# Boundary rows of a stencil computed ahead of the loop, and two coefficient sums made by accumulating transfers

### What is the reference?

```python
# stencil, one-sided differences in the first and last row and column
gradv_Af = _grad(A0 * f, rows) + _grad(A1 * f, columns)
gradvv_Bf = _grad2(B0 * f, rows) + _grad2(B1 * f, columns) \
          + _grad(_grad(B2 * f, columns), rows) + _grad(_grad(B2 * f, rows), columns)
h = maximum(f + (-gradv_Af + gradvv_Bf * 0.5) * dt, 0)
# adapter and layer norm
t = gelu(h @ down_W.T + down_b)
t = t @ expert_W[id].T + expert_b[id] + domain_emb[id]
y = t @ up_W.T + up_b + h
out = (y - mean(y)) / sqrt(var(y) + 1e-5) * gamma + beta
```

### What was edited?

The first and last row of every grid are computed whole in the prologue: the steps on VectorE give `picks` times `dt` and a finished `a`, TensorE multiplies and transposes them into `x_ps`, and ScalarE clips them into `rowsT`. In the loop the two matmuls per half on `ghosts` are gone; ScalarE writes columns 1 to 510 of `xT` from `x_ps` and, in one more small instruction per grid, columns 0 and 511 from `rowsT`. `c_xp` and `c_xm` are no longer zeroed in their border rows. `B1` is added to `c_ym` and to the second half of `c_c` by transfers from SBUF to SBUF that GpSimd issues. For grid 0 and `h == 0` VectorE forms `V` in PSUM, after `Z`, and the column grid is made right behind it. ScalarE scales grid 1 after it has taken two chunks of grid 0, no longer before.

```diff
-            def add_b1(h):
-                pool.tensor_tensor(out=c_c[:, :, H * h:H * h + H], in0=c_c[:, :, H * h:H * h + H], in1=B1s[:, :, H * h:H * h + H], op=ALU.add).then_inc(s["cc_sum"], 1)
-            pool.wait_ge(s["coef_ready"], 3)
+            pool.wait_ge(s["coef_ready"], 2)
             pool.wait_ge(grid_in["B1"], 16)
-            add_b1(0)
+            pool.tensor_tensor(out=c_c[:, :, 0:H], in0=c_c[:, :, 0:H], in1=B1s[:, :, 0:H], op=ALU.add).then_inc(s["cc_sum"], 1)
...
-                pool.wait_ge(s["ghosts_ready"], 1)
+                pool.wait_ge(s["border_done"], 1)
...
                 pool.tensor_tensor(out=D[:, 0, :, 1:H], in0=Z[:, :, 2:H + 1], in1=Z[:, :, 0:H - 1], op=ALU.subtract).then_inc(s["d_done"], 1)
+                pool.dma_start(c_c[:, :, H:DD], B1s[:, :, H:DD], accum_op=ALU.add).then_inc(s["cc_in"], 16)
                 pool.wait_ge(s["w_ready"], 1)
                 pool.tensor_tensor(out=C[:, 0, :, :], in0=f[:, 0, :, 0:H], in1=W[:, :, :], op=ALU.mult).then_inc(s["c_done"], 1)
-                add_b1(1)
-                pool.wait_ge(s["coef_ready"], 5)
+                pool.wait_ge(s["coef_ready"], 3)
+                pool.wait_ge(s["yghost_ready"], 2)
+                pool.dma_start(c_ym[:, :, :].rearrange("p t d -> p (t d)"), B1s.rearrange("p t d -> p (t d)"), accum_op=ALU.add).then_inc(s["cym_in"], 16)
...
-                        pool.wait_ge(s["cym_sum"], 1)
+                        pool.wait_ge(s["cym_in"], 16)
...
+            for n, grid in enumerate((A_grid[1], B_grid[1])):
+                act.dma_start(grid_rows[96 + 2 * n:98 + 2 * n, :], grid[0:S:S - 1, :]).then_inc(s["rows_in"], 16)
...
                 if isinstance(b, int) and b == 0:
                     if h:
-                        act.wait_ge(s["xp_done"], 1)
-                        act.wait_ge(s["xm_done"], 1)
-                        act.wait_ge(s["z_done"], 1)
+                        act.wait_ge(s["uv_done"], 1)
...
-                    act.wait_ge(s["cc_sum"], h + 1)
+                    act.wait_ge(*((s["cc_sum"], 1), (s["cc_in"], 16))[h])
...
             scale_half(0, 0, 1)
+            act.wait_ge(s["rows_ps"], 1)
+            act.activation(rowsT[:, :, :, :].rearrange("p c a b -> p (c a b)"), x_ps[1][:, 0:CB * 2 * NB], ACT.Relu).then_inc(s["rowsT_ready"], 1)
...
                 if not known(b):
-                    scale_half(1, 1, 0)
-                    scale_by_dt(1, 1)
                     act.wait_ge(comb_stored[3], 16)
                 for c in range(CB):
                     act.wait_ge(s["x_ready"], b * CB + (c + 1))
-                    act.activation(xT[:, c, :], x_ps[(c + k) % 2][:, :], ACT.Relu).then_inc(s["x_taken"], 1)
+                    act.activation(xT[:, c, 1:S - 1], x_ps[(c + k) % 2][:, 1:S - 1], ACT.Relu).then_inc(s["x_taken"], 1)
+                    if c == 0:
+                        mine = rowsT[:, :, :, b:b + 1] if isinstance(b, int) else rowsT[:, :, :, bass.ds(b, 1)]
+                        act.activation(xT[:, :, 0:S:S - 1], mine.rearrange("p c a b -> p c (a b)"), ACT.Copy).then_inc(s["ends_set"], 1)
                     if c == 1:
                         if not last:
-                            if known(b):
-                                scale_half(b + 1, 1 - k, 0)
-                                scale_by_dt(b + 1, 1 - k)
+                            scale_half(b + 1, 1 - k, 0)
+                            scale_by_dt(b + 1, 1 - k)
                             centre_weights(b + 1, 1 - k, 0)
                         if known(b):
                             statistics((b - 1) * 2, (2 * (k - 1)) % 4)
@@ -534,6 +540,7 @@
...
                     act.wait_ge(s["x_taken"], b * CB + CB)
+                    act.wait_ge(s["ends_set"], b + 1)
...
+            def border_rows():
+                pe.wait_ge(s["cq_read"], 1)
+                pe.wait_ge(s["border_done"], 1)
+                for c in range(CB):
+                    out = x_ps[1][:, c * 2 * NB:c * 2 * NB + 2 * NB]
+                    pe.matmul(out, ra0[:, 0, c * P:c * P + P], picks[:, :], start=True, stop=False)
+                    last = pe.matmul(out, own_f[:, c * P:c * P + P], ident[0:2 * NB, 0:2 * NB], start=False, stop=True)
+                last.then_inc(s["rows_ps"], 1)
...
-                pe.wait_ge(s["cf_read"], 1)
+                pe.wait_ge(s["rowsT_ready"], 1)
...
-                    pick = picks[:, 0:NB + 1:NB]
-                    pe.matmul(x_ps[c][:, 0:S:S - 1], ghosts[:, c * P:c * P + P], pick, start=False, stop=False, skip_group_check=True)
...
-                    pick = picks[:, :].rearrange("p (s b) -> p b s", b=NB)[:, bass.ds(b, 1), :].rearrange("p a s -> p (a s)")
-                    pe.matmul(bank[:, 0:S:S - 1], ghosts[:, cols], pick, start=False, stop=False, skip_group_check=True)
...
+                step(dve.tensor_tensor(out=both, in0=q, in1=z, op=ALU.subtract))
+                step(dve.tensor_tensor(out=z_terms[:, 2, :], in0=q, in1=z, op=ALU.add))
...
-                        step(dve.scalar_tensor_tensor(out=e, in0=z[:, end[n]:end[n] + 1], scalar=-end[3] * EDGE[n], in1=e, op0=ALU.mult, op1=ALU.add))
+                step(dve.tensor_tensor(out=a[:, 0:DD - 1], in0=a[:, 0:DD - 1], in1=both[:, 1:DD], op=ALU.add))
...
-                step(dve.tensor_tensor(out=total, in0=a, in1=d, op=ALU.add))
+                step(dve.tensor_tensor(out=a[:, 1:DD], in0=a[:, 1:DD], in1=z_terms[:, 2, 0:DD - 1], op=ALU.add))
...
+                dve.wait_ge(s["dt2_in"], 64)
+                dve.wait_ge(s["picks_ready"], 1)
+                step(dve.tensor_scalar(picks[:, :], picks[:, :], dt2[:, :], None, ALU.mult))
                 settle()
-                dve.wait_ge(s["dt2_in"], 64)
-                dve.tensor_scalar(ghosts[:, :], total, dt2[:, :], None, ALU.mult).then_inc(s["ghosts_ready"], 1)
+                ends = a[:, 0:DD:DD - 1]
+                dve.tensor_tensor(out=ends, in0=ends, in1=end_sum[:, :], op=ALU.add).then_inc(s["border_done"], 1)
...
-                dve.wait_ge(s["coef_ready"], 1)
-                dve.memset(c_xp[0:1, 0, :], 0.0).then_inc(s["coef_ready"], 1)
             def minus_grid():
                 dve.tensor_tensor(out=c_xm[:, :, :], in0=c_c[:, :, :], in1=c_xm[:, :, :], op=ALU.add).then_inc(s["coef_ready"], 1)
-                dve.wait_ge(s["coef_ready"], 3)
-                dve.wait_ge(s["picks_ready"], 2)
-                dve.tensor_scalar(c_xm[:, T - 1, :], c_xm[:, T - 1, :], mask[:, :], None, ALU.mult).then_inc(s["coef_ready"], 1)
...
-                dve.wait_ge(s["coef_ready"], 5)
-                add_b1(0)
...
                 dve.tensor_tensor(out=U[:, 0, :, :], in0=u_ps[:, :, :], in1=c_xp[:, :, 0:H], op=ALU.mult).then_inc(s["xp_done"], 1)
-                dve.tensor_tensor(out=V[:, 0, :, :], in0=u_ps[:, :, :], in1=c_xm[:, :, 0:H], op=ALU.mult).then_inc(s["xm_done"], 1)
                 dve.wait_ge(s["z_ready"], 1)
                 dve.tensor_tensor(out=Z[:, :, 0:H], in0=u_ps[:, :, :], in1=c_z[:, :, 0:H], op=ALU.mult).then_inc(s["z_done"], 1)
                 dve.wait_ge(s["u_ready"], 1)
                 dve.wait_ge(s["edge_ready"], 1)
                 dve.tensor_tensor(out=edge_part[:, 0, 1, :, :], in0=u[:, 0, :, 0:4], in1=c_edges[:, 0, 1, :, :], op=ALU.mult).then_inc(s["de_ready"], 1)
                 dve.wait_ge(s["de_ready"], 1)
                 dve.tensor_reduce(D[:, 0, :, 0:1], edge_part[:, 0, 1, :, :], AX.X, ALU.add).then_inc(s["edge_done"], 1)
+                dve.wait_ge(s["z_done"], 1)
+                dve.tensor_tensor(out=u_ps[:, :, :], in0=u_ps[:, :, :], in1=c_xm[:, :, 0:H], op=ALU.mult).then_inc(s["xm_done"], 1)
                 dve.wait_ge(s["d_done"], 1)
                 dve.wait_ge(s["edge_done"], 1)
                 dve.wait_ge(s["xm_done"], 1)
-                dve.tensor_tensor(out=V[:, 0, :, :], in0=V[:, 0, :, :], in1=D[:, 0, :, :], op=ALU.subtract).then_inc(s["uv_done"], 1)
+                dve.tensor_tensor(out=V[:, 0, :, :], in0=u_ps[:, :, :], in1=D[:, 0, :, :], op=ALU.subtract).then_inc(s["uv_done"], 1)
+                column_grid()
                 dve.wait_ge(s["u_ps_ready"], 2)
                 dve.wait_ge(s["z_ready"], 2)
                 dve.tensor_tensor(out=Z[:, :, H:DD], in0=u_ps[:, :, :], in1=c_z[:, :, H:DD], op=ALU.mult).then_inc(s["z_done"], 1)
                 dve.tensor_tensor(out=U[:, 1, :, :], in0=u_ps[:, :, :], in1=c_xp[:, :, H:DD], op=ALU.mult).then_inc(s["xp_done"], 1)
-                column_grid()
                 dve.wait_ge(s["yghost_ready"], 3)
...
-                dve.wait_ge(s["cym_sum"], 1)
+                dve.wait_ge(s["cym_in"], 16)
                 dve.tensor_tensor(out=Ym[:, 0, :, 1:H], in0=u[:, 0, :, 0:H - 1], in1=c_ym[:, :, 0:H - 1], op=ALU.mult).then_inc(s["ym_done"], 1)
-                add_b1(1)
-                dve.wait_ge(s["cym_sum"], 2)
                 dve.tensor_tensor(out=Ym[:, 1, :, 1:H], in0=u_ps[:, :, 0:H - 1], in1=c_ym[:, :, H:DD - 1], op=ALU.mult).then_inc(s["ym_done"], 1)
```

(76 more changed lines are left out.)

### Where does the old version spend its time?

One profiled execution on the slowest core, in us unless ns is written; L12 is line 12 of the kernel. 1 busy time (PEld: TensorE's weight loads), 2 busy tenths in 40 slices (PEclk: granted clock), 3 DMA queues, 4 the chain that ended last, 5 costly groups with the idle time before them and its releaser, 6 DMA issues.

```text
span 641.8 us, 12776 instructions
## 1 busy us (share of the span) xinstructions
PE 611.0 (95%) x3907; PEld 463.4 (72%) x3907; DVE 595.0 (93%) x779; ACT 541.9 (84%) x991; POOL 562.7 (88%) x493
## 2 busy tenths in 40 slices
PE   2995999999999999999999999999999999999994
PEld 1454877777778777787778777787778777787782
DVE  7896799999999999999999999999999999999975
ACT  0764998888899998888899988888899988888874
POOL 2377799999999999999999999999999999999951
PEclk9997999999999999999999999999999999999998
DMA  8978367666666777666666777666666776666452
GB/s 270 332 287 207 99 181 210 159 194 183 174 176 189 207 213 195 170 192 180 173 180 188 208 213 193 171 192 177 174 182 187 213 213 188 175 189 178 89 182 98
DMA packets 33903, 121.65 MB, mean 190 GB/s; under 512 B 3663, under 2 KB 5766, under 8 KB 29150
## 3 DMA queue, kind: packets, MB, share of 16 engines
q1 hardware_dynamic: 24208, 87.80, 36.4%
q0 software_dynamic: 9264, 33.05, 29.9%
q10 hardware_dynamic: 414, 0.59, 0.3%
HBM read 50.09 MB, written 38.31 MB: 138 GB/s over the span
## 4 chain that ended last, share of the span: by engine, by line
POOL 57%; issue 20%; PE 13%; DVE 4%; ACT 2%; DMA 1%; POOLq 1%; ACTq 0%; DVEq 0%
POOL YmDYp L369 19%; POOL C L362 10%; POOL YmDYp L343 8%; POOL YmDYp L345 8%; PE x_ps L645 6%; POOL U L352 4%; POOL var_eps L374 3%; PE x_ps L689 3%; POOL rstd L376 2%; PE y_ps L679 2%; DMA YmDYp<-in_L_cond_B_grid_dram 1%; PE y_ps L681 1%; POOL YmDYp L359 1%; POOL Z L338 1%; DVE c_ym L805 1%
## 5 line engine op out<-in xcount | busy, mean ns | idle before, releaser
L362 POOL TENSOR_TENSOR C<-f,W 128x1024 f32<-128x1024 f32 x63 | 159.4, 2529 | 4.9 <-ACT W L441 0.8
L369 POOL TENSOR_TENSOR YmDYp<-u,c_yp 128x1020 f32<-128x1020 f32 (+1 forms) x63 | 149.4, 2372 | 0.0
L645 PE MATMUL x_ps<-wide,YmDYp 128*128 128x128 f32 x1008 | 141.4, 272 | 6.8 <-ACT xT L518 6.7
L645 PEld LDWEIGHTS x_ps<-wide,YmDYp 128*128 128x128 f32 x1008 | 117.1, 141 | 23.6 <-issue 23.3
L679 PE MATMUL y_ps<-comb,hT 128*128 128x512 f32 x256 | 131.0, 593 | 0.8 <-ACT hT L541 0.8
L689 PE MATMUL x_ps<-xT,downT 128*128 128x512 f32 x256 | 115.2, 593 | 0.7 <-ACT xT L518 0.7
L681 PEld LDWEIGHTS y_ps<-wide,xbT 128*128 128x128 f32 x512 | 64.0, 140 | 67.5 <-issue 67.5
L431 ACT ACTIVATE u_ps<-f,dt_u 128x1024 f32<-128x1024 f32 x64 | 71.4, 1116 | 45.5 <-DVE V L917 38.1
L941 DVE SCALAR_TENSOR_TENSOR y_ps<-y_ps,neg_mean,gamma 128x512 f32<-128x512 f32 x128 | 90.2, 751 | 4.6 <-ACT spent L499 4.6
L957 DVE SCALAR_TENSOR_TENSOR g<-y_ps,rstd,beta 128x512 f32<-128x512 f32 x128 | 89.7, 742 | 1.6 <-POOL rstd L376 1.3
L899 DVE TENSOR_TENSOR Z<-u_ps,c_z 128x1024 f32<-128x1024 f32 x62 | 75.9, 1225 | 14.8 <-ACT u_ps L431 13.0
(11 more groups left out here) (141 smaller groups left out, 1093.2 us busy)
## 6 DMA issues: line engine op xcount, KB each, us to landing
f<-in_x_dram SPq DMA_DIRECT2D x32, 1024.0 KB, 4.9
out_dram<-g SPq DMA_DIRECT2D x64, 512.0 KB, 2.7
U<-YmDYp POOLq DMA_DIRECT2D x63, 512.0 KB, 5.0
comb<-comb_dram SPq DMA_DIRECT2D x32, 258.0 KB, 4.3
comb_dram<-staged SPq DMA_DIRECT2D x1, 1032.0 KB, 4.4
c_c<-in_L_cond_B_grid_dram SPq DMA_DIRECT2D x1, 1024.0 KB, 5.0
c_xm<-in_L_cond_A_grid_dram SPq DMA_DIRECT2D x1, 1024.0 KB, 9.6
g<-in_L_cond_B_grid_dram SPq DMA_DIRECT2D x1, 1024.0 KB, 14.6
```

The costliest lines, as they stand in the source:

```text
L362: pool.tensor_tensor(out=C[:, h, :, :], in0=f[:, k, :, J], in1=W[:, :, :], op=ALU.mult).then_inc(s["c_done"], 1)
L369: pool.tensor_tensor(out=Yp[:, h, :, 0:n], in0=u[:, k, :, lo:lo + n], in1=c_yp[:, :, lo:lo + n], op=ALU.mult).then_inc(s["y_done"], 1)
L645: return pe.matmul(bank[:, t_out * P:t_out * P + P], term, place, start=start, stop=stop, is_transpose=True, skip_group_check=True)
```

### What were the times without the change?

| what | before |
|---|---|
| median of three runs (lowest to highest) | 643.93 us (643.62 to 643.97) |
| the profiled execution: its own time, its span | 643.67 us, 641.8 us |
| TensorE (matmul) busy | 611.0 us, 95% |
| VectorE busy | 595.0 us, 93% |
| ScalarE busy | 541.9 us, 84% |
| GpSimd busy | 562.7 us, 88% |
| granted TensorE clock, mean | 0.991 |
| chain that ended last, shares | GpSimd 57%, issue 20%, TensorE 13%, VectorE 4%, ScalarE 2% |
| start of GpSimd's L343 at grids 4 and 5 of the trace (130.15 and 148.22 us) | 18.07 us apart |
| 120 to 600 us, view of waits: ScalarE at L541 for the down projection (26 times), at L431 for VectorE's `V` (26 times) | 8.1 us, 34.1 us |

### What was expected?

The prediction took GpSimd alone to bound the kernel from about 112 us, TensorE being full by chance. Loop end 0.4, VectorE 0.5 and ScalarE's order 3.7 sum to 4.6 us: 643.9 to 639.3 us, range 636.0 to 643.2.

### What happened to the run time?

Run time stayed within half a per cent, down by 0.45%.

The changed kernel takes 641.45 us (median of nine runs, 639.16 to 643.96) against 644.07 us for the kernel before on the same chip (643.62 to 644.55): ratio 0.9955, 95% interval 0.994 to 0.997. That is about 2.6 us faster.

The account below looks back on a forecast made before the run.

Parts of the forecast that it names:

- GpSimd stands behind nobody in the loop: Loop from about 112 us: GpSimd idles only 0.0 and 3.4 us before its large groups over 53 rounds; no gain per grid.
- It frees TensorE to wait for `Yp`: Loop: without row matmuls TensorE saves 0.6 us of 18.07 per grid and waits for Yp instead, with GpSimd unchanged.
- The 0.6 us: TensorE in the loop: row matmuls cost about 0.15 us each, four to a grid, 0.6 us of 18.07.
- 0.4 us at the end: End of the loop: the row matmuls' removal gains only about 0.4 us there.
- The start gains 0.5 us on VectorE and 3.7 us through ScalarE's order: Start: work leaving VectorE gains 0.5 us; xT before grid 1's scaling mostly removes GpSimd's waits, 3.7 us.
- The transfer of 1 MB: Start: Ym waits for it; 8 to 10 us, issued near 37.5 us, landing near 46.5 us.
- `V` took 3.36 us against 1.2: Start, VectorE: V of grid 0 took 3.36 us against 1.2 for others of its size; this leaves VectorE.
- The strongest way to be slower: Loop: an extra ScalarE instruction, some 0.2 us, may lengthen 28 grids; with a late transfer 646 us; slower 0.12.

### Why the time fell where the prediction did not look

The forecast was 639.3 us in a range of 636.0 to 643.2; 641.45 us lies inside, and faster was right. That it lies inside is luck in part, since two errors went opposite ways: the start, which was to give 4.2 us, lost 0.34 us by grid 5, and the loop, which was to give nothing, gave 2.24 us.

- *GpSimd stands behind nobody in the loop, so the row matmuls that TensorE saves are worth nothing there.* This step failed. It rested on idle times before two groups of large instructions on GpSimd, and the wait lay before a small instruction, `Z`, that was not looked at. Before the change, GpSimd's first instruction of each grid, `Z`, followed the end of ScalarE's `u` by 0.24 to 0.27 us in each of 26 grids, and GpSimd lost 0.072 us per grid there. TensorE was full not by chance but as the engine that set the pace: it was busy for 451.84 of 451.84 us, 25 periods of 18.07 us. **The main cause of the gain is TensorE's loop without the row matmuls:** the period fell from 18.074 to 17.986 us, 2.2 us over 25 grids. With equally large matmuls put back into the changed kernel, the period was 18.072 us and the time 644.17 us (1.0007 of the kernel before, interval 0.9991 to 1.0023). With the row matmuls left out of the kernel before and nothing else changed, the period was 17.991 us and the time 641.30 us (0.9948 of the kernel before, interval 0.9935 to 0.9961).
- *It frees TensorE to wait for `Yp`.* Right for most of the saving, which was put too high: TensorE's busy time fell by 0.46 us per grid and not by 0.6 us, of which 0.09 us shortened the period and 0.37 us became idle time. TensorE now spends 10.5 us in 26 waits for GpSimd's `Yp`, and GpSimd's own 17.99 us is the next limit. The 0.6 us came from four matmuls per grid at 0.15 us, but the 214 records of 0.15 us are eight per grid, two for each matmul, so that figure was not what they cost TensorE.
- *0.4 us at the end.* Right, at 0.3 us: the stretch behind GpSimd's last `Yp` fell from 25.8 to 25.5 us, and was 25.8 us again with the matmuls put back.
- *The start gains 0.5 us on VectorE and 3.7 us through ScalarE's order.* Both terms were too large, and together they came to a loss of 0.34 us at grid 5. The order, by which ScalarE takes two chunks of grid 0 before it scales grid 1, did what was said: TensorE's wait of 6.75 us for `xT` went. But GpSimd's three waits in grids 1 and 2 fell only from 4.1 to 1.9 us, and with the old order put back into the changed kernel GpSimd reached grid 5 only 0.96 us later, not 3.7 us, in an execution whose granted clock was also lower from 48 to 60 us. The transfer of 1 MB that adds `B1` to `c_ym` was mis-sized: it landed 11.3 us after an issue at 38.9 us, not 8 to 10 us after 37.5 us, so that `Ym` began at 50.15 us and not near 46.5 us. The estimate doubled what half the size took in the loop, where the mean busy share of the DMA engines was 0.67 to 0.69; here it was 0.98 to 1.05 from 44 to 56 us. Four stores of the expert table ran beside it, landing 8.8 to 10.9 us after their issue, against 3.6 to 5.5 us for the same stores before.
- *`V` took 3.36 us against 1.2.* Right: from PSUM it took 1.22 us. But the first instruction of the column grid, now right behind `V`, ran beside GpSimd's `C` and took 4.70 us against 2.28 us before. So it started 4.5 us earlier than before and ended only 2.1 us earlier (38.05 against 40.16 us), and then the transfer of `c_ym` held the start up.
- *The strongest way to be slower, the extra ScalarE instruction in the circle of `u_ps` and `V`.* It did not happen. The instruction took 0.21 to 0.25 us, and the changed loop (17.986 us) is no longer than that of the kernel before without its row matmuls and without the new instruction (17.991 us).

Had the transfer landed as early as forecast, part of that gain may have been lost again. With `B1` added to `c_ym` by VectorE again in the changed kernel, GpSimd began grid 1 4.2 us earlier and grid 5 only 1.2 us earlier, as TensorE then waited 5.0 us for another transfer, the one that adds `D` to `U` in grid 1. By the intervals the two kernels could not be told apart in time (0.9933 with 0.9909 to 0.9956 against 0.9955 with 0.994 to 0.997). Why that other transfer took 7.6 us stays open.

### What carries over to other kernels?

Where several engines are almost full, look for the one that never pauses. Here that was TensorE, which set the pace, although the chain that ended last ran through GpSimd for 57% of the span. Look also for a distance between two instructions that is the same to 0.03 us in every turn: such a wait can be too small for the list of waits, and yet it is paid in every turn. Taking work off the pace-setter pays only down to the period of the next engine, here 0.09 of 0.46 us per grid. And where work moves from an engine to a transfer, size the transfer by what lands beside it at that place: here 1 MB took 11.3 us in the prologue, where twice the 5.0 us of 512 KB in the loop had been taken as the upper bound.

### What was not expected of the hardware?

A VectorE instruction of 16 elements per partition with both inputs in SBUF took 3.38 us in the changed kernel, while GpSimd's two products ran from 39.47 to 44.00 us; one of the same form took 0.16 us while GpSimd stood still. Timeline of the changed kernel:

```profile
30.14 0.16 DVE L860 TENSOR_TENSOR edge_part<-u,c_edges 128x16 f32<-128x16 f32 x1
...
39.47 2.69 POOL L324 TENSOR_TENSOR YmDYp<-u,c_yp 128x1024 f32<-128x1024 f32 x1
...
40.67 3.38 DVE L878 TENSOR_TENSOR edge_part<-u,c_edges 128x16 f32<-128x16 f32 x1
...
41.80 2.20 POOL L350 TENSOR_TENSOR YmDYp<-Z 128x1020 f32<-128x1020 f32 x1
```

It ended at 44.05 us, when GpSimd had ended, and so was not let in between GpSimd's two products. The Trainium skill, page "SBUF — State Buffer", section "Who interferes with whom", says that a VectorE instruction with two SBUF inputs contends with a GpSimd instruction that reads SBUF. The same section calls the ports that the two share an exclusive lock, and says that the order of issue decides who blocks. On the contention the trace agrees, 3.38 against 0.16 us. On the order it does not, by the recorded starts: VectorE's instruction started at 40.67 us, ahead of GpSimd's second product at 41.80 us, and still ended after it.

In another place it was the other way round. In the kernel before, `V` of grid 0, with both inputs in SBUF, started at 32.33 us beside GpSimd's `C` and ended at 35.69 us, while GpSimd's next instruction took 3.34 us and ended after it, at 37.91 us:

```profile
32.25 2.35 POOL L316 TENSOR_TENSOR C<-f,W 128x1024 f32<-128x1024 f32 x1
...
34.57 3.34 POOL L297 TENSOR_TENSOR c_c<-c_c,g 128x1024 f32<-128x1024 f32 x1
```

There VectorE was let in. What decides between the two cases was not tried.
